# Indirect transfers in rounds: gathers wait for the round in front, scatters wait after every eight

## The diff under test

The gather of round k waits until round k-1 has landed; before, it waited for round k-2. The wait after the scatters moves into the loop over the sequences, so that GpSimd waits after every eight scatters until they have landed, and not once for all at the end. Nothing else is altered.

```diff
@@ between_layers, GpSimd
                         if e[0] == "gather":
                             _, b, q = e
                             k_at = at[e]
-                            if k_at >= 2:
-                                pool.wait_ge(back_s[(k_at - 2) % NB], 16 * PER * TOPK * ((k_at - 2) // NB + 1))
+                            if k_at:
+                                pool.wait_ge(back_s[(k_at - 1) % NB], 16 * PER * TOPK * ((k_at - 1) // NB + 1))
                             if k_at >= NB:
                                 pool.wait_ge(summed, k_at - NB + 1)
@@ linear_attention, GpSimd
                     pool.wait_ge(slots_set, 1)
                     for s in seqs:
                         place(pool, s, x3_rows, slots)
-                    for s in seqs:
                         pool.wait_ge(placed[s.b], 16 * NT)
```

## The computation

```python
def _L2_ffn_ref(x, ...):
    ...
    topk_scores, topk_idx = jax.lax.top_k(scores, TOPK)
    topk_scores = topk_scores / jnp.clip(topk_scores.sum(axis=-1, keepdims=True), 1e-12, None)
    h = jax.nn.silu(jnp.einsum('nd,ehd->neh', flat, gate_w)) * jnp.einsum('nd,ehd->neh', flat, up_w)
    expert_out = jnp.einsum('neh,edh->ned', h, down_w)
    sel = jnp.take_along_axis(expert_out, topk_idx[:, :, None], axis=1)
    out = (sel * topk_scores.astype(flat.dtype)[:, :, None]).sum(axis=1)
    out = out + jax.nn.silu(flat @ sgate_w.T) * (flat @ sup_w.T) @ sdown_w.T
    ...

def _L3_ffn_ref(x, W1, b1, W2, b2, Wr, br):
    ...
    indices = jnp.argmax(routing_probs, axis=-1)
    for i in range(num_experts):
        mask = (indices == i).astype(x.dtype)[..., None]
        xi = x * mask
        h = jax.nn.relu(xi @ W1[i] + b1[i])
        out = out + (h @ W2[i] + b2[i])
    ...
    # every layer, in the caller: x = x + s * silu(ffn(xn)), with xn = layernorm(x)
```

## The kernel as it stood

| what | value |
|---|---|
| time, median of 3 runs | 2577.17 us (2576.39 to 2582.99) |
| profiled execution: its own time | 2575.85 us |
| profiled execution: span | 2574.0 us |
| busy: TensorE, VectorE, ScalarE, GpSimd | 81%, 65%, 49%, 33% |
| first and last gather (`b_back`) issued at | 2178.3 and 2348.8 us |
| first and last combine (L2578, eight operations each) starts at | 2198.53 and 2387.85 us |
| first and last scatter (`x_rows`, L1959) issued at | 2417.8 and 2457.4 us |
| first operation of the next stage (loads of `t_xs`) | 2463.85 us |

### Its profile

The page is one execution under the profiler, slowest core; times in us unless marked ns, Lnnn a source line. Parts: engine busy times, 40 slices in busy tenths (PEclk is TensorE's granted clock), DMA queues, the critical chain, the costliest instruction groups (busy, mean ns, idle before and its releaser), DMA issues. The chain is left out here.

```text
span 2574.0 us, 43069 instructions
## 1 busy us (share of the span) xinstructions
PE 2093.1 (81%) x14862; PEld 1231.5 (48%) x14862; DVE 1668.4 (65%) x3941; ACT 1262.5 (49%) x1917; POOL 837.4 (33%) x1048
## 2 busy tenths in 40 slices
PE   3777778775598898898998778999999799877565
PEld 1455555553234444444444333444443597555365
DVE  6767776663585675675865988887877254556534
ACT  2344434333065666666666335565666454233244
POOL 1325344345010020110210123433333376774343
PEclk8888888887598999999999789999999999888688
DMA  2112110002211111020110002121221554111223
GB/s 69 38 48 58 46 22 2 2 3 61 83 42 49 34 53 34 27 65 21 34 54 23 18 21 75 52 83 49 85 61 43 181 151 121 51 49 27 96 59 102
DMA packets 116406, 140.97 MB, mean 55 GB/s; under 512 B 23729, under 2 KB 94546, under 8 KB 111159
## 3 DMA queue, kind: packets, MB, share of 16 engines
q1 hardware_dynamic: 75391, 92.69, 12.6%
q0 software_dynamic: 13696, 32.02, 4.2%
q10 hardware_dynamic: 27126, 13.75, 1.9%
HBM read 85.64 MB, written 52.21 MB: 54 GB/s over the span
## 5 line engine op out<-in xcount | busy, mean ns | idle before, releaser
L1684 ACT ACTIVATE a_prob<-a_st 128x1024 f32<-128x1024 f32 (+3 forms) x768 | 607.8, 812 | 491.0 <-PE a_st L1542 357.9
L1780 DVE TENSOR_REDUCE a_mpart<-a_mx 128x1 f32<-128x512 f32 (+2 forms) x704 | 453.7, 685 | 120.2 <-PE a_mx L1505 111.0
L1505 PE MATMUL a_mx<-a_ka,a_qa 96*128 96x512 bf16 (+3 forms) x1536 | 427.6, 342 | 76.6 <-DVE a_mpart L1777 25.7
L1539 PE MATMUL a_st<-a_qa,a_ka 96*128 96x512 bf16 (+3 forms) x1536 | 420.0, 336 | 20.6 <-ACT a_prob L1684 14.0
L1777 DVE CUSTOM_DVE_ANT_0 a_mx<-a_mx,mask_wide 128x384 f32<-128x384 f32 (+1 forms) x512 | 309.0, 647 | 127.8 <-PE a_mx L1505 126.9
L1557 PE MATMUL a_acc<-a_prob,a_v_aug 128*9 128x512 f32 (+3 forms) x3072 | 326.8, 501 | 0.0
L1505 PEld LDWEIGHTS a_mx<-a_ka,a_qa 96*128 96x128 bf16 x1536 | 137.7, 100 | 359.9 <-DVE a_mpart L1780 99.1
L1542 PE MATMUL a_st<-w_mask_t,identb 128*128 128x128 bf16 x1024 | 211.7, 226 | 0.0
L1539 PEld LDWEIGHTS a_st<-a_qa,a_ka 96*128 96x128 bf16 x1536 | 150.1, 100 | 118.0 <-ACT a_prob L1684 34.2
L1428 POOL DMA_INDIRECT x_rows<-l_xn,l_slots x128 | 124.7, 974 | 247.7 <-ACT a_prob L1684 236.8
L1964 POOL DMA_INDIRECT b_back<-y_rows,l_slots x128 | 133.3, 1041 | 39.4 <-issue 36.7
(11 more groups left out here) (468 smaller groups left out, 4199.5 us busy)
## 6 DMA issues: line engine op xcount, KB each, us to landing
a_qa<-q_parts_dram SPq DMA_DIRECT2D x96, 192.0 KB
a_ka<-k_parts_dram SPq DMA_DIRECT2D x96, 192.0 KB
x_rows<-mask_wide SPq DMA_DIRECT2D x25, 512.0 KB, 3.5
t_xs<-x_rows ACTq DMA_DIRECT2D x40, 256.0 KB, 2.8
y_rows<-t_y POOLq DMA_DIRECT2D x40, 256.0 KB
q_parts_dram<-a_parts SPq DMA_DIRECT2D x24, 256.0 KB, 3.1
k_parts_dram<-a_parts SPq DMA_DIRECT2D x24, 256.0 KB, 3.8
t_held<-in_l_experts SPq DMA_DIRECT2D x7, 768.0 KB, 13.3
```

Source lines behind the costliest of these rows:

```text
L1505: ins = pe.matmul(to, qa[G % NQ][0:QK_PAD, h0 + k, qi * P:(qi + 1) * P], ka[G % NQ][:, h0 + k, lo:hi], start=not masked_first, stop=k == p ...
L1539: ins = pe.matmul(to[:, lo:HALF], ka[G % NQ][:, h, j * P:(j + 1) * P], qa[G % NQ][0:QK_PAD, h, ch * HALF + lo:(ch + 1) * HALF], start=True ...
L1684: act.activation(prob[:, k_at % NP_, 2 * pair:2 * pair + 2, lo:HALF], sring[s % 2][:, :, lo:HALF], ACT.Exp, scale=1.0 if alibi(G // NG) el ...
L1780: dve.tensor_reduce(mpart[:, G % 2, h0:h0 + per, qi, piece], slot[:, 0:per * width].rearrange("p (k w) -> p k w", k=per), X, ALU.max).then ...
```

## Measured

The edit cost 0.57% of the run time.

The changed kernel takes 2594.79 us (median of 10 runs, 2588.09 to 2597.40). The kernel before, beside it, took 2580.16 us (10 runs, 2573.55 to 2583.47). The ratio is 1.0057, with a 95% interval of 1.0045 to 1.0069: slower by 14.6 us by the medians, by 11.6 to 17.8 us by the interval. The profiled execution took 2594.14 us, its span is 2592.3 us. The profiled execution of before, 2575.85 us, was one of that kernel's shorter ones, so the two traces differ by more than the medians do.

The account below looks back on a forecast made before the run. The prediction took the chain behind the fourth combine and the final scatters as bounding. Gather boundaries, 6.3 us, and scatter boundaries, 5.7 us, summed to 12 us, or 2589; it forecast 2588.5 us, between 2583.5 and 2592.

Parts of the forecast that it names:

- the fourth combine: Gather stage, VectorE: the combine short of data, idle 1.92 us until its transfer; sequence 0's serial normalization and routing follow.
- the price of a gather boundary: Gather stage, GpSimd: each added wait for landing between rounds costs 2.6 + 0.86 - 1.34 = 2.1 us.
- the delay passes on: Behind the fourth combine: the serial chain passes on whole the 6.3 us from three gather boundaries.
- The rival: Chain behind the fourth combine takes up its 6.3 us; only the scatters' 5.7 us stay, 2583; chance within 0.3%: 0.2.
- the scatter term: Scatter stage, GpSimd: three boundaries on the path, each 2.3 + 0.86 - 1.28 = 1.9 us, together 5.7 us.
- the gather term: Gather stage: three boundaries ahead of the fourth combine, 6.3 us; the other twelve, 25 us, stay within later combines' slack.

## Afterwards

### Why the direction was right and the size too small

The mechanism was right: waits for landing that lie on the way to the end. Two sizes of the forecast failed, the time of the kernel before from which its sum started (3.0 us too low) and the term for the scatters (1.2 us too small).

**The main cause.** The change costs six waits for landing on the way to the end, three ahead of the fourth combine and three between the scatters. With the tighter gather wait alone the kernel was slower by 0.20% (0.09 to 0.31), with the waits between the scatters alone by 0.20% (0.10 to 0.31); with both it was slower by 0.57% (0.45 to 0.69), 14.6 us. The two parts add up to less than the whole, but the intervals are wide enough for that. In the traces the three waits ahead of the fourth combine are worth 5.6 us (the fourth combine starts 50.5 to 50.9 us into the stage in the three profiles with them, mean 50.8, and 44.6 to 45.9 us in the five profiles without, mean 45.2) and the scatter boundaries 6.9 us (46.5 us from first to last scatter, 39.6 before). Together that is 12.5 us, which lies inside the measured 11.6 to 17.8 us. The remaining 2.1 us of the medians' difference are not told apart from the spread of the runs.

**Right: which gather waits count.** The prediction took the fourth combine as the only one short of data. With the tighter wait for rounds 1 to 3 alone the kernel was slower by 0.16% (0.08 to 0.25). With it for rounds 4 to 15 alone it was not slower (0.9997, 0.9988 to 1.0007), though GpSimd waited 29.6 us at those twelve boundaries and the gathers ended 26 us later: the combines follow far enough behind. With the tighter waits the third combine is short of data too (3.13 us in the changed kernel), but the fourth waits for one boundary more and sets the delay.

**Right: the price of a gather boundary.** Forecast were 2.1 us, from landing after issue (2.6) plus restart after a release (0.86) less the usual distance (1.34). GpSimd's idle time at a boundary is 2.40 us on average instead of 0.30, which is 2.10 more. The Trainium skill (DMA: Bandwidth & Descriptors, Anatomy of one DMA) puts the fixed cost of one transfer issued by GpSimd at about 2.0 us, mostly completion; the landings of 2.3 and 2.6 us here agree.

**Right: the delay passes on.** The rival was that idle time behind the fourth combine takes it up again. The distance from the fourth to the last combine would then be some 6 us shorter in the kernels with the tighter wait; it is 167.3 to 170.4 us in the three profiles of them and 165.7 to 169.6 us in the five others. The means, 169.2 and 167.8, differ by 1.4 us the other way, which so few profiles with this spread do not tell from nothing.

**Wrong: the scatter term, 5.7 us forecast, 6.9 measured.** The prediction gave all three boundaries the same 1.9 us, from a landing 2.3 us after issue. Two cost 1.8 us. The first costs 3.3 us, because its scatters land while the weights of layer 3 are loaded, 3.8 to 6.2 us after their issue. The 2.3 us could not show this: the trace of before has landings for the 16 scatters of the last two rounds alone, and these come after the load. The load itself stood in that trace, beside the first round, which was issued from 2417.79 to 2426.81. One window of the kernel before and three of the kernel after, whose last two columns are the DMA share and GB/s:

```profile
2421.00:2427.00 6.00, 5.12 (x15) 2.08 (x14) 4.15 (x10) 2.45 (x9) 4.48 (x6) 0.87 1.03 382
```
```profile
2430.00:2436.00 6.00, 4.80 (x11) 2.21 (x12) 3.63 (x9) 2.32 (x8) 4.47 (x6) 0.72 1.04 395
2436.00:2439.00 3.00, 2.56 (x11) 1.22 (x10) 1.67 (x5) 1.74 (x6) 2.39 (x3) 1.00 1.03 390
2439.00:2442.00 3.00, 2.87 (x24) 2.47 (x23) 1.29 (x4) 0.58 (x2) 0.36 (x1) 1.00 0.30 104
```

In the kernel after, the last scatter of the first round was issued at 2438.39, in the second of its three rows. With the loads put behind the first eight scatters the long boundary became the second one (7.8 us from start to start) and the first fell from 4.5 to 3.15 us, the length of the others, which shows the cause. The Trainium skill (DMA: Bandwidth & Descriptors, Issuing engines are not separate DMA queues) says that transfers of all issuing engines run on the same 16 DMA engines and interleave; the moved boundary agrees. The late landing was there before the change too: by the records of the trace the first round's semaphore rose as late as 2430.76, 3.95 us after the round's last scatter. Nothing waited for it then.

**Wrong: the level and the range.** The prediction added 11.3 us to a median of three runs, 2577.17 us, whose spread alone was 6.6 us. In ten runs beside the changed kernel, those three among them, the kernel before took 2580.16 us, and 2582.02 us in 30 later runs. A spread of that size is there ahead of the change, in code that no version alters: the gather stage began 2175.4 to 2184.7 us into the span in the eight profiles. Of the 6.3 us by which 2588.5 was short of 2594.8, 3.0 are this level, and 3.3 are the cost, 11.3 us forecast and 14.6 measured: the scatter term was 1.2 too small, the gather term (6.3, measured 5.6 on average) 0.7 too large, the forecast stood 0.7 below its own sum (2577.17 + 12), and the remaining 2.1 are within the spread. A range that ended at 2592 had left no room for the spread of its starting point.

**Not shown to be the change's: TensorE's lower clock.** The traces before and after differ by 18.3 us, of which 4.2 us lie between the fourth and the last combine, in matmuls that ran at a granted clock of 0.50 where it had been 1.00. A second profile of the unchanged kernel shows the same two products at 0.50 (3.78 and 3.63 us where the first profile had 2.02 twice), and nearly the same distance from the fourth to the last combine (169.6 us, 169.9 after the change, 165.7 in the first profile). With the tighter gather wait alone the trace showed the last combine 10.5 us late, and the interval of the times excludes that (at most 8.0 us). In 30 runs of the unchanged kernel on one chip the clock granted over the whole execution varies from 0.895 to 0.900, and the runs with less of it are longer (medians of 2584.1 us at 0.895 and 0.896, and of 2579.4 us at 0.900); the first profile of before has 0.900. So the clock varies between executions of one program, and the difference of this pair of profiles overstates the cost. Whether the tighter waits make them more frequent stays open: both products were slow in the two profiles with all fifteen tighter gather boundaries, one of two in each of the two where only some were tighter, and in the four profiles with the gathers as before none, none, both and both. The Trainium skill (TensorE: Matmul & The Clock Gate, What's actually happening) says of a kernel's start that the number of matmuls at the lower clock varies from run to run of one kernel; the two profiles of the unchanged kernel show such a variation in mid-kernel.

### What to carry to other kernels

A wait for landing between rounds of back-to-back transfers costs landing plus restart less the usual distance, here about 2 us, but only at those boundaries that lie ahead of a consumer short of data; find that consumer by an idle time that its data end, and count the boundaries in front of it. Read the landing time for a new wait from the stretch in which the wait will stand: a median from quiet queues misses what a bulk load beside it adds, and a landing line may count only some of the transfers, so ask it for the stretch itself. Before adding a difference of a few microseconds to a baseline, widen the range by the spread of the baseline's runs, and profile the unchanged program twice before a stretch of slow matmuls is put down to the change.

### What was not expected of the hardware

A scatter round that has to land under a bulk load is held up far longer than its own 2.3 us: with the weight loads begun behind the first eight scatters, the next round's landing kept GpSimd idle for 6.82 us, against 2.12 to 2.18 us at the boundaries without loads. And TensorE's granted clock in the same stretch of the same program, after the same idle time (3.42 and 3.41 us), was 1.00 in one profile and 0.50 in the other; the fourth and the last combine lie 165.7 us apart in the one and 169.6 us in the other.
